# Three row-maximum chunks per key step instead of two, and output projection ahead of the value projections, in a decoder layer

**Trace summary.** How to read it: one execution, slowest core, us unless ns; L and a number is a source line. 1 busy time by engine, 2 the same in 40 slices (tenths; PEclk the granted TensorE clock), 3 DMA queues, 4 the chain that set the end, 5 groups by cost and what they waited for, 6 DMA issues and landing times.

```text
span 1318.4 us, 24651 instructions
## 1 busy us (share of the span) xinstructions
PE 1180.1 (90%) x7948; PEld 747.9 (57%) x7948; DVE 925.4 (70%) x1820; ACT 646.0 (49%) x1541; POOL 441.3 (33%) x586
## 2 busy tenths in 40 slices
PE   6898898898896889988799869989899999999997
PEld 2454454455455644466345644456444788888885
DVE  4856756756854978687675967867877677777776
ACT  1541541551552746676466836668476443333331
POOL 3644544544542720053001510034000243343443
PEclk9999899899898989999899989999999999999999
DMA  8000000000100010000100010000100343333311
GB/s 329 18 1 0 16 0 0 16 0 0 45 0 0 2 51 2 1 2 11 43 2 1 1 53 2 1 2 1 39 1 25 99 146 112 110 108 110 111 60 48
DMA packets 24373, 51.81 MB, mean 39 GB/s; under 512 B 4169, under 2 KB 8203, under 8 KB 24141
## 3 DMA queue, kind: packets, MB, share of 16 engines
q1 hardware_dynamic: 21788, 40.72, 9.7%
q10 hardware_dynamic: 2480, 9.77, 1.9%
HBM read 49.16 MB, written 1.32 MB: 38 GB/s over the span
## 4 chain that ended last, share of the span: by engine, by line
PE 49%; issue 8%; DVE 7%; ACT 3%; POOL 2%; DVEq 0%; ACTq 0%; POOLq 0%
PE outs L1491 8%; PE xscore L1471 7%; PE wide L749 7%; PE wide L1438 6%; PE wide L775 3%; PE outs L749 3%; PE xturn L749 3%; PE xscore L775 3%; PE wide L1338 2%; ACT probs L2070 2%; PE wide L1369 2%; PE xscore L1338 1%; DVE mx_part L1766 1%; DVE qTx L1791 1%; DVE kTx L1701 1%
## 5 line engine op out<-in xcount | busy, mean ns | idle before, releaser
L2070 ACT ACTIVATE probs<-xscore 128x512 f32<-128x512 f32 (+1 forms) x416 | 225.3, 593 | 120.1 <-PE xscore L1471 117.9
L1766 DVE TENSOR_REDUCE mx_part<-wide 128x1 f32<-128x448 f32 x352 | 198.0, 618 | 22.3 <-PE wide L1438 21.4
L1016 POOL TENSOR_TENSOR act_w<-prod,mix_w 128x512 f32<-128x512 f32 x66 | 107.1, 1624 | 183.4 <-DVE prod L920 177.7
L1471 PE MATMUL xscore<-qTx,kTx 128*128 128x256 bf16 (+1 forms) x832 | 137.6, 283 | 25.7 <-issue 10.6
L1491 PE MATMUL outs<-probs,v 128*32 128x256 f32 (+2 forms) x1792 | 143.8, 395 | 0.1
L1471 PEld LDWEIGHTS xscore<-qTx,kTx 128*128 128x128 bf16 (+1 forms) x832 | 64.1, 100 | 121.7 <-ACT probs L2070 79.6
L474 POOL TENSOR_TENSOR probs<-probs,rden 128x256 f32<-128x256 f32 (+1 forms) x128 | 101.9, 828 | 87.2 <-DVE rden L403 87.2
L518 ACT ACTIVATE probs<-score,negm 128x128 f32<-128x128 f32 (+1 forms) x256 | 104.2, 422 | 43.4 <-DVE negm L387 43.4
L1438 PE MATMUL wide<-kTx,qT 128*128 128x448 bf16 (+1 forms) x448 | 108.1, 342 | 2.3 <-ACT v L2060 1.9
L306 PE MATMUL proj<-shared,xT 128*128 128x512 f32 x192 | 93.2, 616 | 12.6 <-DMA b_qkv<-in_qkv_b 10.8
L749 PE MATMUL wide<-h_parts,w_parts 128*128 128x512 f32 x420 | 103.6, 394 | 0.5 <-DVE gated L912 0.5
(11 more groups left out here) (196 smaller groups left out, 2299.4 us busy)
## 6 DMA issues: line engine op xcount, KB each, us to landing
mix_w<-mix_rows SPq DMA_DIRECT2D x66, 256.0 KB, 3.4
weights<-in_pairs SPq DMA_DIRECT2D x33, 384.0 KB, 3.1
ctxT<-in_ctxT SPq DMA_DIRECT2D x3, 1601.0 KB, 6.8
shared<-in_qkv_wT ACTq DMA_DIRECT2D x3, 1024.0 KB, 10.4
w_out<-in_out_wT ACTq DMA_DIRECT2D x1, 2048.0 KB, 20.3
ctxT<-in_ctxT ACTq DMA_DIRECT2D x1, 1601.0 KB, 20.6
b_qkv<-in_qkv_b ACTq DMA_DIRECT2D x3, 512.0 KB, 11.9
xT<-in_xT SPq DMA_DIRECT2D x4, 256.0 KB, 2.7
```

What stands on the lines that cost most here:

```text
L1016: self.nc.gpsimd.tensor_tensor(self.act_w[:, par, :], self.prod[:, par, :], self.mix[c][:, slot, :], ALU.mult)\
L1471: mm = nc.tensor.matmul(score[pair][0:n, e * T:(e + 1) * T], kT[:, g * GH + j, t * P:t * P + n], qT[:, g % 2, j, :], start=True, stop=True)
L1766: nc.vector.tensor_reduce(mx_part[:, q, e, c - 1:c] if c else mx[:, q, e, 0:1], max_bank(g, i)[:, 0:cols], AX_X, ALU.max).then_inc(mx_read ...
L2070: nc.scalar.activation(probs[0:n, m % 6, :, :].rearrange("p e t -> p (e t)"), score[pair][0:n, :], ACT.Exp).then_inc(exp_done, 1)
```

**Timings so far.**

| what | value |
|---|---|
| median of 3 runs | 1321.74 us (1317.19 to 1321.94) |
| profiled execution, its time | 1320.27 us |
| its span | 1318.4 us |
| PE (matmul) busy | 1180.1 us (90%) |
| DVE (VectorE) busy | 925.4 us (70%) |
| ACT (ScalarE) busy | 646.0 us (49%) |
| POOL (GpSimd) busy | 441.3 us (33%) |
| mean granted TensorE clock | 0.972 |

**Reference program.**

```python
q = rms_norm(x @ w_q.T + b_q, g_q).reshape(b, -1, HEADS, HEAD_DIM)
k = rms_norm(ctx_txt @ w_k.T + b_k, g_k)   # the first 257 tokens have weights of their own
v = ctx_txt @ w_v.T + b_v
img_x = attention(q, k_img, v_img)         # softmax over the 257 image tokens
txt_x = attention(q, k, v, kv_mask)        # softmax over the 1344 text tokens
out = (txt_x + img_x).reshape(b, -1, DIM) @ w_o.T + b_o
x = layernorm(x + out)
```

**Modification.** 24 instead of 16 chunks are placed in the key steps 11 to 18, three a step instead of two. Eight are left behind the joint steps; one late value projection follows each of the first seven of them, where one followed every second. The output projection moves from behind the second remaining chunk to the end of the last joint step. The places of the layer norm's parts among the remaining chunks are set anew. `max_bank`, which gives two banks to the early chunks, stays as it is.

```diff
-    EARLY, EARLY_STEP, PER_STEP = 2 * UNITS, K_TILES - 2, 2
-    I_PROJ, I_STATS, I_NORM, I_TURN = EARLY + 1, EARLY + 2, EARLY + 9, EARLY + 13
+    EARLY, EARLY_STEP, PER_STEP = 3 * UNITS, K_TILES - 2, 3
+    S_PROJ = JOINT_STEPS - 1
+    I_STATS, I_NORM, I_TURN = EARLY + 1, EARLY + 5, EARLY + 6
...
         def late_values(i):
 
-            t, odd = divmod(i - EARLY, 2)
-            return range(V_EARLY + t, V_EARLY + t + 1) if not odd and V_EARLY + t < K_TILES else ()
-
-        assert V_EARLY % 2 == 0 and K_TILES - V_EARLY <= (N_CH - EARLY) // 2
+            t = V_EARLY + i - EARLY
+            return (t,) if t < K_TILES else ()
+
+        assert V_EARLY % 2 == 0 and K_TILES - V_EARLY <= N_CH - EARLY
...
-                if g == 0 and i in (0, UNITS):
+                if g == 0 and i < EARLY and i % UNITS == 0:
                     tiles = -(-(CHUNKS[c][0] + CHUNKS[c][1]) // P)
                     wait_copies(pe, b, tiles)
...
                     if step == S_ATTN:
                         turn_attn(b)
+                    if step == S_PROJ:
+                        project_out(b)
                 for i in range(EARLY, N_CH):
                     max_chunk(b + 1, 0, i)
                     for t in late_values(i):
                         project_values(b + 1, t)
-                    if i == I_PROJ:
-                        project_out(b)
                     if i == I_TURN:
                         turn_x2(b)
```

**Outcome.** The kernel now needs 2.7% more time.

The kernel took 1355.24 us (1353.94 to 1357.31, 4 runs), against 1320.3 us for the kernel before (4 runs): a ratio of 1.0269, with a 95% interval from 1.0243 to 1.0295, so about 35 us slower. The profiled execution has a span of 1352.1 us, 33.7 us more than before.

The account below looks back on a forecast made before the run. Key steps were taken as held by TensorE and VectorE in turn, the part behind by VectorE. 9 + 1.5 - 4, some 6 us per section, in four sections gave 24 us slower: 1345 us, range 1326 to 1358 us.

Parts of the forecast that it names:

- The mechanism: In key steps, the third chunk waits for its own step's first maximum, TensorE standing about 1.8 us in the first ones.
- The mean stall: TensorE's average loss per key step, as VectorE works off its lag: 1.1 us, 9 us for eight steps.
- The sum: Net per section: 9 us stalls plus 1.5 us moved chunks minus 4 us gain, some 6 us; 24 us in four.
- The gain behind the key steps: With eight maxima fewer behind the key steps, that part takes near 11 us against 15: about 4 us a section.
- The other side, no stall at all: Third chunk hardly waits in key steps; about 2 us net gain per section, 1314 us; chance of over 0.5% faster 0.10.

**Why the prediction was right in its direction and short by 11 us.**

The main cause of the 35 us is that the third chunk of a key step has no bank of its own. With 24 early chunks on two banks, TensorE waited 39.3 us before these chunks over the whole execution, against 2.3 us before the change; with a third bank in all eight steps, and everything else of the change kept, 4.0 us of the waits were left and the kernel took 1319.41 us beside 1319.73 us for the kernel before.

- **The mechanism: right.** It was forecast that the third chunk waits for the first maximum of its own step, which VectorE takes at the end of its step, and that this takes about 1.8 us in the first two steps. They took 1.90 and 1.82 us.
- **VectorE's eight more maxima were not the price.** One more reduction of 448 columns in each key step of the kernel before, for which nobody waits, made it 1321.96 us beside 1319.12 us; and with the third maximum cut to 16 columns in the changed kernel, the waits stayed at 39.3 us and the time at 1359.86 us. Where an engine has little idle time, it can still matter far more who waits for it than how much it does.
- **The order of the projections was not the price.** Alone, with two chunks a step, it gave 1322.03 us beside 1319.12 us.
- **The mean stall was nearly right.** The sum had 1.1 us a step, 9 us a section; it was 1.3 us in the first section with attention beside it, 10.41 us in eight steps, and 1.2 us over all four sections. The forecast said that later steps lose less, and four of them did lose just 0.53 us. But the fifth lost 2.48 us: there VectorE normalises the outputs of the batch that ends before it comes to its maxima. In part the new stalls took the place of older waits for ScalarE's copies (2.2 us before, 0.4 us after), so that TensorE's idle time in the key steps rose by only 7.9 us.
- **A term was missing: the clock.** After some of the stalls the granted TensorE clock fell for a while to its lower level of 1.2 GHz, from 2.4. The stretches at 605.95 and 615.81 us show a mean of 0.56 and 0.55, and in the next section it was 0.50 from 764.28 to 776.00 us, where the kernel before has 1.00 throughout both sections. Ahead of the first, PE was busy 1.28 of 3.37 us, ahead of the second 3.50 of 6.51 us. The value projection of four matmuls took 1.91 instead of 1.09 us, the one of eight 3.35 instead of 1.89, and a turning of keys 1.48 instead of 1.06: 2.7 us in this section. In the four sections TensorE's busy time in the key steps rose by 3.7, 4.2, 5.7 and 4.1 us; with a third bank in all eight steps, at a granted clock of 1.00, it rose by 1.6 and three times 1.9 us. The rest, an estimate of some 10 us of the 35, is the price of the clock. The Trainium skill, page "TensorE: Matmul & The Clock Gate", section "Part 1: The HAM clock gate", says that the array has two speeds, 1.2 and 2.4 GHz, and that an idle array drops to the slower. The trace agrees on the two speeds: the matmuls took nearly twice as long there. But the array was not idle throughout ahead of them, it only stood in stalls between its bursts. With the stalls gone (third bank in all steps) the projection was back at 1.03 us.
- **The gain behind the key steps was over-sized.** 4 us a section were forecast, from near 15 to near 11 us; 2.8 us came (14.78 to 11.99 us). The 15 us before the change hold the output projection, and the 11 us do not: the change moves it to the end of the key steps, but it goes on taking its time, and the sum had it in neither term. From the end of the output projection, at 630.76 us, to the last turning at 641.02 us the part took 10.26 us, with a last wait of 2.01 us where about 2 had been forecast; the projection took the 1.73 us ahead of that (629.03 to 630.76). In the section ahead of the loop there is no output projection, but that part took only 12.0 us before the change, and 9.7 after.
- **The sum.** A net loss of 6.5 us a section, called some 6, had been forecast, 24 us in four. It was 8.0 us in the section ahead of the loop, 9.3, 10.1 and 9.1 us in the three within it, and 34.9 us in all by the measured times. Over the four sections the key steps grew by 47.1 us, where 42 had been forecast, and the parts behind them shrank by 10.6 us instead of 16. So about half of the miss lies in the key steps, where the clock cost more than the older waits that went gave back. The other half lies behind them: the output projection that was left out of the sum, and the shorter part in the section ahead of the loop.
- **The other side, no stall at all, had been put at 1314 us.** With a third bank it is 1319.41 us: the first section in the loop is 0.8 us shorter and not some 2. Its key steps grew by 1.9 us, in which the eight chunks moved there take TensorE 8 x 0.19 us, and the part behind them shrank by 2.7 us and not 4, for the same output projection.

That the third chunk needed a borrowed bank follows from the kernel's own count: two score banks, four wide ones, one for the outputs and one for turning. The Trainium skill, page "PSUM — Partial Sum Buffer", section "PSUM: the matmul accumulator", gives eight banks for each partition, so this kernel holds them all. No run here shows that number itself. The third bank was found in time, not in space, in the banks of the turned queries and of the outputs, which stood idle in those steps.

**What to carry to other kernels.**

Before you put one more matmul into a pipeline step, count the buffers that its results rotate through: a step may place no more of them ahead of its consumer than there are buffers, or the producer waits for the consumer within the step, and two engines that overlapped take turns. Here that cost 35 us for eight moved chunks in each of four sections, though neither of the two engines' busy time grew by more than 8.3 us. Look for a bank that is idle in just those steps before you give the idea up, and price the moved work itself, as with no stall it was about even.

**What the runs showed of the hardware.**

The falls of the granted clock followed stalls of only 1.8 to 2.5 us between bursts of matmuls, in a kernel with TensorE busy for 88% of its span. Not each stall brought one: in the first section with attention beside it the granted clock was still 1.00 from the end of the first stall, of 1.90 us, to the end of the second, of 1.82 us (597.79 to 602.50 us). In the third key step of that section PE then worked without a gap for 3.35 us at a mean clock of 0.56 (605.95 to 609.30 us), so a stall was paid for a second time, in the work behind it: 2.7 us on top of 10.41 us of waits in this section.
